# First stage of a two-layer LoRA and dequantised-weight kernel: x blocks first, at even distances

## The chip, the cores and the metric

The kernel runs on one core of a Trainium2 chip. The metric is the device time of one execution in microseconds, as the median over several executions. Beside it stands one execution recorded by the hardware profiler, from which all rows below are read.

## The reference

Eight batches of 512 tokens with 2048 features. Each batch has one LoRA adapter of rank 16 chosen by an index; the result is added to x, and the sum goes through a weight that is the given one plus a weighted sum of eight integer matrices, and is added again.

```python
Bx = einsum('bni,bri->bnr', x, B[ids]); x = x + einsum('bnr,bor->bno', Bx, A[ids])
dW = einsum('i,ijk->jk', scale * wscale, wq) + dot(scale, zp)
db = einsum('i,ij->j', scale * bscale, bq) + dot(scale, zp)
x = x + einsum('bsi,oi->bso', x, weight + dW) + (bias + db)
```

x is (8, 512, 2048) float32, wq is (8, 2048, 2048) int32, weight is (2048, 2048), A is (64, 2048, 16), B is (64, 16, 2048).

## The kernel before

The output is x·V + t·G, where V is the transposed sum weight + dW + identity, t is the block's product with B, and G is A after V. Products are made in float16 as high and low parts (three matmuls for each contraction step of 128), the rank-16 part in bfloat16 parts as one extra "stack product".

Stages. The **first stage** builds the first half of V (1024 output columns: eight weight rows of 128, `ROWS` = 8) and multiplies the first eight blocks of 128 tokens (`FIRST` = 8) by it, in 32 tiles of 256 columns (`STEPS` = 4 groups of 256 columns, eight blocks each). The **main stage** multiplies the other 24 blocks by this half while it builds the second half; then come the second half for batch 0 and, for the rest, products by a seven-multiplication scheme. Only the first stage's order is touched by the change.

A **weight row** costs 16 scaled additions of 128x1024 pieces on VectorE (`v_terms`, L989), fed by 1 MB loads of wq on SyncE's queue (L413) into four places for rows 0 to 3, and into three from row 4. The row is then finished by adding the identity (L994), ScalarE sums absolute values (`v_abs`, L677), VectorE makes a power-of-two scale (`v_scale`, L998 to L1001), ScalarE scales (`v_scaled`, L693), TensorE transposes in four groups (`v_turn`, L1289), ScalarE copies out the high part (L684) and VectorE makes the low part (`v_lo`, L961). GpSimd makes the bias parts (`v_parts`), TensorE spreads the inverse scale (`v_spread`, L1296) and ScalarE stores a bias row (`v_rows`, L702 to L707).

An **x block** goes the same way: 1 MB load on ScalarE's queue (`load_first_x`, L670), `x_abs` (L677, two halves), `x_scale` (L965 to L957 and L1123), `x_scaled` (L721), `x_turn` (L1289 and L684), `x_lo` (L961). Then t of the block: `t` (L1316, L1317), `t_copy`, `t_parts` on GpSimd, `tt`. B and A of the eight adapters come by eight loads each on GpSimd's queue (L510, L513), are scaled, and B is transposed, stored and loaded back batch by batch (`b_out`, `b_load`).

When two weight rows are finished, `g` (L1307) multiplies A by these 256 columns, `g_parts` (L1042 to L1050) splits it on VectorE, and `stacks` on GpSimd issues 20 loads and stores (L527, L532, L389). Eight **tiles** follow: 48 matmuls each (L1374), the stack product (L1383), a copy out by ScalarE (`evacuate`, L742), a product and a store by GpSimd (L540, L542).

The order is written out by hand. Every operation has a planned place in units of one 128x1024 addition (16 units a weight row), in the tables `B_STEPS`, `A_STEPS`, `X_STEPS`, `T_STEPS`, `V_STEPS`, `G_STEPS`, `TILE_STEPS`. `place` puts them in the list `first_steps`, which is sorted by place, and each engine runs its own operations strictly in that order. The transposes share four PSUM banks: a group waits until the low part of the group four before it has been made (`tr_free`). In the text "unit 18.5" is a place in this plan, and `v_lo(1)` is that operation for row 1.

Of the kernel before, what the change touches and what calls it, by code (L numbers as in the profile page):

```python
# [19 lines left out]
def build_program(nc, x, ids, scale, wq, wscale, bq, bscale, zp, lora_a, lora_b, weight, bias, out):  # L20
# [8 lines left out]
    P = 128  # L29
    BATCHES, SEQ, D = x.shape  # L30
# [42 lines left out]
    with ctx:  # L73
# [23 lines left out]
        x_places = [x_nat[:], space[:, 5 * D:6 * D], x_nat[:], space[:, 0:D]]  # L97
        x_places += [x_nat[:], space[:, 0:D], x_nat[:], x_nat[:], x_nat[:]]
        X_OTHER = (1, 3, 5)
# [3 lines left out]
        vt0_rest = vt0[:, 1].rearrange("p s k o -> p (s k o)").bitcast(I32)  # L103
# [51 lines left out]
        sums = sb("sums", [P, 8], F32)  # L155
# [24 lines left out]
        x_in, x_in_other = map(sem, ("x_in", "x_in_other"))  # L180
# [20 lines left out]
        back_in = [sem("back_in0"), sem("back_in1")]  # L201
        out_free = [sem("out_free0"), sem("out_free1")]
# [34 lines left out]
        place(0, BIAS_STEPS + B_STEPS + A_STEPS, 0)  # L237
# [24 lines left out]
        assert count == SETUP_GROUPS  # L262

# [137 lines left out]
        def _(sp):  # L401
            AHEAD = 5

            def load_whole(r, adapters):
                for a in adapters:
# [89 lines left out]
        def _(pool):  # L495
# [40 lines left out]
            def store_tile(dst, n, parity, cols):  # L536

                own = out_sb[:, parity, 0:cols.stop - cols.start]
                pool.wait_ge(acc_free, n + ACC_BANKS + 1)
                pool.tensor_tensor(own, own, v_inv[:, cols], ALU.mult).then_inc(out_ready, 1)  # L540
                pool.wait_ge(out_ready, n + 1)
                pool.dma_start(dst, own).then_inc(out_free[parity], 16)  # L542
# [35 lines left out]
            for kind, i in first_steps:  # L578
# [7 lines left out]
                elif kind == "x_lo" and i == PER_BATCH:  # L586
# [70 lines left out]
            for s in range(2):  # L657
                pool.wait_ge(out_free[s], 16 * (P4_END // 2))
# [5 lines left out]
        def _(act):  # L664
# [3 lines left out]
            def load_first_x(q):  # L668
                done = x_in_other if q in X_OTHER else x_in
# [39 lines left out]
            def x_abs_sums(q, place=x_nat[:]):  # L709
                act.drain()  # L710
                if isinstance(q, int) and q in X_OTHER:
                    act.wait_ge(x_in_other, 16 * (X_OTHER.index(q) + 1))
                elif isinstance(q, int) and q < FIRST:
                    act.wait_ge(x_in, 16 * (q + 1 - sum(other < q for other in X_OTHER)))
                else:
                    act.wait_ge(x_in, 16 * (q + 1 - len(X_OTHER)))
                abs_sums(place, 0, x_abs)
# [19 lines left out]
            def evacuate(n, pair, parity, inv, size):  # L737

                act.wait_ge(tile_done, n + 2)
                if not (isinstance(pair, int) and pair == 0):  # L740
                    act.wait_ge(out_free[parity], 16 * pair)
                act.activation(out_sb[:, parity, 0:size], acc[parity][:, 0:size], ACT.Copy,  # L742
# [14 lines left out]
            load_first_x(1)  # L757

            for kind, i in first_steps:
                g = first_group.get((kind, i))  # L760
                if kind == "b_abs":
# [765 lines left out]
```

## Time and profile before

| | us |
|---|---|
| median of 3 executions (1621.12 to 1626.05) | 1621.9 |
| the profiled execution, by the device | 1625.46 |
| its span in the trace | 1623.8 |
| first stage in the trace (to the first 512-column tile) | 386.6 |

TensorE is busy for 91% of the span, VectorE 60%, ScalarE 33%, GpSimd 23%. In the rows, PE is TensorE's matmul, DVE VectorE, ACT ScalarE, POOL GpSimd; a name with q is a queue or sequencer. Times are microseconds from the start of the span. "idle before" is the time the engine stood still before the group, with what ended it.

### The profile page before, as it was taken

The numbers are of one execution on the slowest core, as the hardware profiler recorded it, in microseconds if no ns is written. First come the engines' busy times: TensorE is split into PE (matmuls) and PEld (weight loads), VectorE is DVE, ScalarE is ACT, GpSimd is POOL, SyncE is SP. The second block draws the span as 40 slices with busy tenths as digits, with TensorE's granted clock in tenths as the row PEclk, the third lists the DMA queues.
The fourth block names the chain that finished last, engine by engine and source line by source line (L and its number), as shares of the span: only waits on it lengthen the run. The fifth ranks groups of instructions, "written<-read, shape, count | busy, mean of one in ns | idle before, by whom it ended". The sixth has DMA issues, their size and how long they took to land.

```text
span 1623.8 us, 22671 instructions
## 1 busy us (share of the span) xinstructions
PE 1485.6 (91%) x8946; PEld 840.3 (52%) x8946; DVE 966.6 (60%) x1578; ACT 527.9 (33%) x832; POOL 371.6 (23%) x539
## 2 busy tenths in 40 slices
PE   0346899999999999999999999999999999999996
PEld 0335788877555555555555554444444444444442
DVE  1787778714554646454545548967656666666650
ACT  0465432322435343434434332222222222222220
POOL 2024463642111111111211111111212122212111
PEclk9767999999999999999999999999999999999998
DMA  9686679885676758585766742312222222322210
GB/s 284 233 337 261 256 300 363 291 317 182 224 260 218 248 207 295 183 297 184 271 225 234 258 159 81 135 46 92 85 90 87 79 85 83 98 95 100 89 62 26
DMA packets 82218, 301.12 MB, mean 185 GB/s; under 512 B 18633, under 2 KB 22171, under 8 KB 62784
## 3 DMA queue, kind: packets, MB, share of 16 engines
q1 hardware_dynamic: 51056, 188.00, 33.2%
q10 hardware_dynamic: 14768, 70.13, 11.7%
q0 software_dynamic: 16288, 41.55, 7.1%
q8 instruction: 70, 1.15, 0.3%
q14 instruction: 36, 0.29, 0.1%
HBM read 226.05 MB, written 73.18 MB: 184 GB/s over the span
## 4 chain that ended last, share of the span: by engine, by line
PE 81%; DMA 6%; DVE 4%; ACT 3%; issue 3%; POOL 1%; DVEq 1%; POOLq 0%; ACTq 0%; SPq 0%
PE acc L1390 32%; PE tr L1455 18%; PE acc L1455 13%; PE acc L1374 7%; PE tr L1289 5%; PE g_ps L1307 2%; ACT xf L677 1%; DMA wq_sb<-in_wq 1%; DMA half<-in_lora_a 1%; DVE v_nat L989 1%; PE misc L1316 1%; PE tr L1461 1%; PE acc L1395 1%; DVE xt L961 1%; DMA bias_stack<-b_row 0%
## 5 line engine op out<-in xcount | busy, mean ns | idle before, releaser
L1390 PE MATMUL acc<-vt,xt 128*128 128x512 f16 x2304 | 524.2, 379 | 0.0
L1390 PEld LDWEIGHTS acc<-vt,xt 128*128 128x128 f16 x2304 | 222.2, 98 | 233.6
L540 POOL TENSOR_TENSOR out_sb<-out_sb,v_inv 128x512 f32<-128x512 f32 (+1 forms) x88 | 92.5, 1052 | 628.0 <-ACT out_sb L742 627.9
L989 DVE SCALAR_TENSOR_TENSOR v_nat<-wq_sb,coef,v_nat 128x1024 f32<-128x1024 int32 x166 | 206.7, 1279 | 3.1 <-DMA wq_sb<-in_wq 3.0
L961 DVE TENSOR_TENSOR xt<-tr,xt 128x512 f16<-128x512 f32 x104 | 71.0, 690 | 170.7 <-ACT xt L684 170.7
L641 POOL TENSOR_TENSOR xt<-xt,v_inv 128x512 f32<-128x512 f32 x56 | 70.7, 1262 | 396.2 <-ACT xt L904 395.6
L1455 PE MATMUL tr<-vt,wq_sb 128*128 128x512 f16 x672 | 149.6, 379 | 0.8 <-issue 0.8
L1455 PE MATMUL acc<-half,wq_sb 128*128 128x512 f16 x672 | 149.6, 379 | 0.0
L1374 PE MATMUL acc<-vt,half 128*128 128x256 f16 x1152 | 131.1, 275 | 1.4 <-ACT out_sb L742 1.4
L1374 PEld LDWEIGHTS acc<-vt,half 128*128 128x128 f16 x1152 | 113.0, 99 | 16.4 <-ACT out_sb L742 2.2
L742 ACT ACTIVATE out_sb<-acc,x_sc 128x512 f32<-128x512 f32 (+1 forms) x80 | 47.9, 600 | 211.3 <-PE acc L1395 125.0
L1455 PEld LDWEIGHTS tr<-vt,wq_sb 128*128 128x128 f16 x672 | 65.6, 98 | 80.6 <-issue 1.3
L1455 PEld LDWEIGHTS acc<-half,wq_sb 128*128 128x128 f16 x672 | 65.7, 98 | 79.4
L684 ACT ACTIVATE xt<-tr 128x512 f16<-128x512 f32 x104 | 60.5, 592 | 99.0 <-PE tr L1289 98.9
L1289 PE MATMUL tr<-ident,x_nat 128*128 128x128 f32 x464 | 71.2, 285 | 18.5 <-ACT x_nat L721 18.4
L1289 PEld LDWEIGHTS tr<-ident,x_nat 128*128 128x128 f32 x464 | 69.5, 193 | 32.5 <-ACT x_nat L721 18.8
L1390 PE MATMUL acc<-half,xt 128*128 128x512 f16 x384 | 84.2, 379 | 0.0
L1239 DVE TENSOR_TENSOR xf<-xf 128x512 f32<-128x512 f32 x56 | 83.9, 1537 | 0.0
L721 ACT ACTIVATE x_nat<-x_nat,x_sc 128x2048 f32<-128x2048 f32 x29 | 58.1, 2002 | 59.8 <-DVE x_sc L957 59.8
L1455 PE MATMUL tr<-half,v_nat 128*128 128x512 f16 x336 | 74.8, 379 | 0.0
L1455 PE MATMUL tr<-vt,x_nat 128*128 128x512 f16 x336 | 74.8, 379 | 0.0
L1455 PE MATMUL acc<-vt,x_nat 128*128 128x512 f16 x336 | 74.8, 379 | 0.0
(197 smaller groups left out, 1858.8 us busy)
## 6 DMA issues: line engine op xcount, KB each, us to landing
wq_sb<-in_wq SPq DMA_DIRECT2D x128, 512.0 KB, 5.3
wq_sb<-in_wq SPq DMA_DIRECT2D x38, 1024.0 KB, 7.9
x_nat<-in_x ACTq DMA_DIRECT2D x29, 1024.0 KB, 7.0
xt_parts<-xt ACTq DMA_DIRECT2D x26, 1024.0 KB
wq_sb<-xt_parts SPq DMA_DIRECT2D x42, 512.0 KB, 4.0
vt<-in_wq SPq DMA_DIRECT2D x16, 1024.0 KB, 8.6
out<-out_sb POOLq DMA_DIRECT2D x56, 256.0 KB, 3.1
out<-xt POOLq DMA_DIRECT2D x56, 256.0 KB, 3.1
```

What stands on the lines that cost most here:

```text
L540: pool.tensor_tensor(own, own, v_inv[:, cols], ALU.mult).then_inc(out_ready, 1)
L641: pool.tensor_tensor(own, own, v_inv[:, cols], ALU.mult).then_inc(pair_mult, 1)
L684: act.activation(dst, group_view(tr[bank]), ACT.Copy).then_inc(hi_done, 1)
L721: act.activation(place, place, ACT.Copy, scale=x_sc[:, scale_slot, 0:1]).then_inc(x_scaled, 1)
L742: act.activation(out_sb[:, parity, 0:size], acc[parity][:, 0:size], ACT.Copy, scale=inv).then_inc(acc_free, 1)
L961: dve.tensor_tensor(dst, group_view(tr[bank]), part_hi, ALU.subtract).then_inc(tr_free, 1)
L989: dve.scalar_tensor_tensor(dst, whole, coef[:, 0, a:a + 1], dst, ALU.mult, ALU.add).then_inc(wq_used, 1)
L1239: dve.tensor_tensor(f_tile(2 + j), f_tile(2 + j), f_tile(j), ALU.subtract).then_inc(prep_step, 1)
L1289: last = pe.transpose(tr[bank][:, i * P:(i + 1) * P], by_tile[:, m * GROUP + i, :], ident[:])
L1374: pe.matmul(bank, xt_first[q][:, px, k, :], v_columns(0, pv, k, step * GP, GP), start=(k == 0 and s == 0), stop=False)
L1390: pe.matmul(bank[:], xt[:, slot, px, k, :], v_columns(half, pv, k, col, TILE), start=(k == 0 and s == 0), stop=False)
L1455: last = pe.matmul(bank[:], x_part[:, px, k, :], v_part(pv, k), start=(start and k == 0 and s == 0), stop=False, skip_group_check=True)
```

## The change

The x blocks' places are given one by one (`X_AT`): every 4 units from unit 1 instead of every 6 from unit 9. B's steps move from units 2 to 11.5 to 13.5 to 22, A's from 3 to 14 to 16.5 to 27. The t's get places of their own (30 to 55), `g` comes 2.2 units earlier, and tiles start at unit 39 with a distance of 3.4 instead of 48.5 with 3; the first tile of a later step comes 8 instead of 14 units after its two rows. x has three places instead of two used in turn, and three blocks are loaded at the start. Finished tiles of the first stage have four places instead of two. The scale of A has a diagonal of its own, each x block's sums have columns of their own, and waits are added on the shared PSUM banks `g_ps` and `misc`.

```diff
-        x_places = [x_nat[:], space[:, 5 * D:6 * D], x_nat[:], space[:, 0:D]]
-        x_places += [x_nat[:], space[:, 0:D], x_nat[:], x_nat[:], x_nat[:]]
+        x_three = [x_nat[:], vt0_rest[:, 2 * D:3 * D].bitcast(F32), vt0_rest[:, 3 * D:4 * D].bitcast(F32)]
+        x_places = [x_three[q % 3] for q in range(FIRST)] + [x_nat[:]]
...
+        out_quarters = out_sb[:].rearrange("p n (h c) -> p (n h) c", h=2)
+        diag_a = sb("diag_a", [P, P], F32)
...
-        X_FIRST_AT, X_EVERY = 9, 6
-        TILE_FIRST_AT, TILE_EVERY, TILE_AFTER_STEP = 48.5, 3, 14
-        BIAS_STEPS = ((1.5, "offsets"), (5.5, "bias_column"))
-        B_STEPS = ((2, "b_abs"), (3.5, "b_scale"), (4, "b_turn"), (8.5, "b_lo"), (9, "b_out"), (11.5, "b_load"))
-        A_STEPS = ((3, "a_abs"), (3.5, "a_sum"), (6, "a_scale"), (6.5, "a_spread"), (8, "a_scaled"), (10, "a_hi"), (14, "a_lo"), (129.5, "a_out"))
+        TILE_FIRST_AT, TILE_EVERY, TILE_AFTER_STEP = 39, 3.4, 8
+        X_AT = (1, 5, 9, 13, 17, 21, 25, 29)
+        T_AT = (30, 33, 36, 39, 46, 49, 52, 55)
+        BIAS_STEPS = ((4.5, "offsets"), (8.5, "bias_column"))
+        B_STEPS = ((13.5, "b_abs"), (15, "b_scale"), (15.8, "b_turn"), (18.5, "b_lo"), (18.6, "b_out"), (22, "b_load"))
+        A_STEPS = ((16.5, "a_abs"), (17, "a_sum"), (20, "a_scale"), (20.5, "a_spread"), (22, "a_scaled"), (24, "a_hi"), (27, "a_lo"))
+        A_OUT_AT, B_MORE_AT = 130, 39.1
         X_STEPS = ((0, "x_abs"), (1.8, "x_scale"), (2.25, "x_scaled"), (3.69, "x_turn"), (6.75, "x_lo"))
-        T_STEPS = ((7.05, "t"), (9.57, "t_copy"), (9.77, "t_parts"), (11.67, "tt"))
+        T_STEPS = ((0, "t"), (0.9, "t_copy"), (1.1, "t_parts"), (2.8, "tt"))
-        G_STEPS = ((8.9, "g"), (11, "g_parts"), (12.5, "stacks"))
+        G_STEPS = ((6.7, "g"), (8.8, "g_parts"), (10.3, "stacks"))
...
         for q in range(FIRST):
-            place(X_FIRST_AT + X_EVERY * q, X_STEPS + T_STEPS, q)
+            place(X_AT[q], X_STEPS, q)
+            place(T_AT[q], T_STEPS, q)
...
                 act.wait_ge(tile_done, n + 2)
-                if not (isinstance(pair, int) and pair == 0):
-                    act.wait_ge(out_free[parity], 16 * pair)
+                if n < MAIN_N0:
+                    own = out_quarters[:, n % 4]
+                    if n >= 4:
+                        act.wait_ge(first_out[n % 4], 16 * (n // 4))
...
             load_first_x(0)
             load_first_x(1)
+            load_first_x(2)
...
-                    if i + 2 < FIRST - 1:
-                        if i + 2 == X_OTHER[1]:
-                            act.wait_ge(a_lo, 1)
-                        load_first_x(i + 2)
+                    if i + 3 < FIRST:
+                        load_first_x(i + 3)
```

## Rows read from the trace of the kernel before

**Rows 1.** Stretches of the stage, by weight row: PE, PEld, DVE, ACT, POOL busy, clock, DMA.
```profile
76.40:112.00 35.60, 15.06 (x153) 13.49 (x154) 32.77 (x59) 24.67 (x39) 8.64 (x21) 0.62 0.81 321
112.00:156.50 44.50, 22.75 (x221) 19.60 (x220) 34.15 (x58) 25.43 (x42) 19.55 (x40) 0.73 0.73 293
156.50:197.30 40.80, 36.06 (x341) 32.11 (x340) 30.59 (x49) 19.84 (x34) 14.86 (x34) 0.87 0.67 254
260.30:288.40 28.10, 25.55 (x231) 22.70 (x230) 25.76 (x33) 8.01 (x13) 15.27 (x24) 1.00 0.89 348
316.10:386.60 70.50, 66.53 (x614) 58.76 (x613) 9.96 (x26) 18.11 (x32) 24.84 (x48) 0.98 0.66 248
```

**Rows 2.** Timeline of TensorE: start, length, line, operation, idle before.
```profile
154.77 7.98 PE L1374 MATMUL acc<-vt,xt 128*128 128x256 f16 x48
179.84 5.75 PE L1374 MATMUL acc<-vt,half 128*128 128x256 f16 x48
269.30 2.03 PE L1289 MATMUL tr<-ident,half 128*128 128x128 f32 x16
274.49 5.40 PE L1307 MATMUL g_ps<-vt,half 128*128 128x256 f16 x48 [1.17 <-ACT b_row L705]
327.61 1.97 PE L1289 MATMUL tr<-ident,half 128*128 128x128 f32 x16
386.61 5.34 PE L1390 MATMUL acc<-vt,xt 128*128 128x512 f16 x24
```

**Rows 3.** Stretch from the third tile to row 7's transposes, same columns as rows 1.
```profile
179.80:327.60 147.80, 142.03 (x1301) 126.00 (x1301) 115.24 (x138) 47.40 (x83) 77.16 (x127) 1.00 0.86 327
```

**Rows 4.** Timeline of VectorE.
```profile
10.49 2.48 DVE L989 SCALAR_TENSOR_TENSOR v_nat<-wq_sb,coef,v_nat 128x1024 f32<-128x1024 int32 x2 [0.16 <-issue]
19.27 0.23 DVE L1062 CAST xf<-xf 128x128 f32<-128x128 int32 x1 [6.30 <-DMA xf<-in_bias]
41.13 0.16 DVE L1086 TENSOR_TENSOR tot<-sums 128x1 f32<-128x1 f32 x1 [18.59 <-ACT xf L677]
103.25 2.48 DVE L961 TENSOR_TENSOR half<-tr,half 128x512 f16<-128x512 f32 x4
108.03 0.15 DVE L965 TENSOR_TENSOR tot<-sums 128x1 f32<-128x1 f32 x1
109.14 0.15 DVE L1123 COPY x_inv<-x_sc 128x1 f32<-128x1 f32 x1
111.74 0.32 DVE L994 TENSOR_TENSOR half<-half,ident 128x128 f32<-128x128 f32 x1
315.85 0.29 DVE L994 TENSOR_TENSOR half<-half,ident 128x128 f32<-128x128 f32 x1
```

**Rows 5.** Loads of x blocks 0 and 1 at the start: issue and time to landing.
```profile
L670 ACTq DMA_DIRECT2D x_nat<-in_x x1: 500/500/500, 4.2 to 4.2; - x1
DMA to landing us min/median/max: 26.9/26.9/26.9
...
L670 ACTq DMA_DIRECT2D half<-in_x x1: 595/595/595, 4.8 to 4.8; - x1
DMA to landing us min/median/max: 35.6/35.6/35.6
```

**Rows 6.** Timeline of ScalarE: x block 3 from its sums to its last copy.
```profile
104.37 1.06 ACT L677 ACTIVATE xf<-half 128x1024 bf16<-128x1024 f32 x1
109.14 2.00 ACT L721 ACTIVATE half<-half,x_sc 128x2048 f32<-128x2048 f32 x1 [2.41 <-DVE x_sc L957]
114.92 0.60 ACT L684 ACTIVATE half<-tr 128x512 f16<-128x512 f32 x1 [0.26 <-PE tr L1289]
```

**Rows 7.** Chain that ended last, in order of time: start, length, what.
```profile
330.61 8.07 DMA bias_stack<-b_row
...
342.44 6.86 DMA g_st<-xf
```

**Rows 8.** Waits of TensorE from 130 to 330 us: total, times, longest.
```profile
PE acc L1374 <- ACT out_sb L742: 0.9, 2, 0.5
```

More of the change, by code:

```diff
@@ L201, in build_program @@
         back_in = [sem("back_in0"), sem("back_in1")]
+        bias_ok = sem("bias_ok")
+        first_out = [sem(f"first_out{n}") for n in range(4)]
         out_free = [sem("out_free0"), sem("out_free1")]
@@ L235, in place @@
             first_steps.extend((start + at, kind, i) for at, kind in steps)
-        place(0, BIAS_STEPS + B_STEPS + A_STEPS, 0)
+        place(0, BIAS_STEPS + B_STEPS + A_STEPS + ((A_OUT_AT, "a_out"), (B_MORE_AT, "b_more")), 0)
         for r in range(ROWS):
@@ L262, in build_program, with x_sums_at, g_ps_free, misc_free @@
         assert count == SETUP_GROUPS
+        def x_sums_at(q):
+            return 8 + 2 * q if q < FIRST else 0
+        g_ps_users = [("bias", 0)] + [s for s in first_steps if s[0] in ("a_spread", "v_spread", "g")]
+        misc_users = [s for s in first_steps if s[0] in ("a_sum", "t")]
+        def g_ps_free(eng, kind, i):
+            before, n = g_ps_users[g_ps_users.index((kind, i)) - 1]
+            if before == "bias":
+                eng.wait_ge(bias_ok, 1)
+            elif before == "a_spread":
+                eng.wait_ge(a_scaled, 1)
+            elif before == "v_spread":
+                eng.wait_ge(v_row, n + 1)
+            else:
+                eng.wait_ge(g_free, n + 1)
+        def misc_free(eng, kind, i):
+            at = misc_users.index((kind, i))
+            if at:
+                before, n = misc_users[at - 1]
+                if before == "a_sum":
+                    eng.wait_ge(a_diag, 1)
+                else:
+                    eng.wait_ge(tt_ok, n + 1)
         X_PLACE = len(whole_places) - 1
@@ L541, in store_tile @@
                 pool.wait_ge(out_ready, n + 1)
[L542 removed]
+                pool.dma_start(dst, own).then_inc(done, 16)
             def t_parts(q):
@@ L585, in _ @@
                     load_bt(0)
-                elif kind == "x_lo" and i == PER_BATCH:
+                elif kind == "b_more":
                     pool.wait_ge(t_done, PER_BATCH)
@@ L668, in load_first_x @@
             def load_first_x(q):
-                done = x_in_other if q in X_OTHER else x_in
+                done = x_in_place[q % 3] if q % 3 else x_in
                 act.dma_start(x_places[q], x_v[q]).then_inc(done, 16)
@@ L710, in x_abs_sums @@
                 act.drain()
[L711 to L714, printed above, removed]
-                else:
-                    act.wait_ge(x_in, 16 * (q + 1 - len(X_OTHER)))
-                abs_sums(place, 0, x_abs)
+                if q < FIRST and q % 3:
+                    act.wait_ge(x_in_place[q % 3], 16 * (q // 3 + 1))
+                elif q < FIRST:
+                    act.wait_ge(x_in, 16 * (q // 3 + 1))
+                else:
+                    act.wait_ge(x_in, 16 * (q - FIRST + X_NAT_FIRST + 1))
+                abs_sums(place, x_sums_at(q), x_abs)
             def x_to_scale(q, scale_slot, place=x_nat[:]):
@@ L739, in evacuate @@
                 act.wait_ge(tile_done, n + 2)
[L740 to L742 removed]
+                if n < MAIN_N0:
+                    own = out_quarters[:, n % 4]
+                    if n >= 4:
+                        act.wait_ge(first_out[n % 4], 16 * (n // 4))
+                else:
+                    own = out_sb[:, parity, 0:size]
+                    if n < MAIN_N0 + 2:
+                        for q in range(4):
+                            act.wait_ge(first_out[q], 16 * (MAIN_N0 // 4))
+                    else:
+                        act.wait_ge(out_free[parity], 16 * (pair - MAIN_N0 // 2))
+                act.activation(own, acc[parity][:, 0:size], ACT.Copy,
                                scale=inv).then_inc(acc_free, 1)
@@ L1292, in v_spread @@
             def v_spread(r, pieces):
-                if pieces:
+                if pieces is None:
+                    g_ps_free(pe, "v_spread", r)
+                else:
                     pe.wait_ge(g_free, pieces)
```

36 lines of the change are left out of this document (23 added, 13 removed).

## The prediction

> **What bounds the kernel now.** I read the stretches by weight row first [rows 1]. The clock and busy columns show two different halves of the first stage. Up to 156.5 us VectorE is the busy one (32.8 of 35.6 us, 34.2 of 44.5) and TensorE does half as much, at a granted clock of 0.62 and 0.73, that is mostly at its 1.2 GHz level. From the third tile on TensorE is the busy one: 142.0 of the 147.8 us until it starts row 7's transposes [rows 3], at clock 1.00. VectorE finishes row 7 at 315.85 [rows 4], and TensorE reaches its transposes only at 327.61 [rows 2]. The scaled row is ready earlier: 315.85 and 0.3 for the identity, 2.4 for the sums behind up to 2 of a copy, 1.7 for the scale, 2.0 for the scaling is about 324. So the stage ends as it does because tiles started late and then ran nearly without a gap: 179.84 (tile 2), 327.61 (last tile of step 2 done), 386.61 (main stage). The last 59.0 us are row 7's transposes, `g`, and eight tiles, with 66.5 of 70.5 us busy [rows 1]. The main stage and what follows, 1623.8 - 386.6 = 1237.2 us, is not edited. The question is therefore when tile 2 starts, and whether the rows can keep up behind it.
>
> **The start.** Today VectorE waits 6.3 us for the bias data and 18.6 us for B's sums (until 41.13) [rows 4]. In the change nothing of B stands before unit 13.5, but x_scale(0) stands at unit 2.8. x block 0 lands at 4.24 + 26.9 = 31.1 [rows 5], its sums take 2.4 (two of 1.06 with their reads [rows 6]), so the scale starts at 33.6. Before it VectorE has the terms of two loads, 10.5 to 15.5. One wait of 18 us takes the place of two of together 25, and VectorE goes on at about 34.8 instead of 42. The third x load joins the queue of the first two. The row shows block 1 landing at 4.8 + 35.6 = 40.4, with SyncE's and GpSimd's loads under way beside it. I take 41.5 for it, when ScalarE wants it, and about 50 for block 2, wanted at 51.5: both just in time. The Trainium skill, "DMA: Bandwidth & Descriptors", section "Issuing engines are not separate DMA queues", says that loads from different engines end on the same 16 DMA engines and interleave; by it the third block delays B, A and the wq pieces. The late landings of rows 5 agree, and it would make B some 4 us later, which is hidden here because B is wanted 25 us later than before.
>
> **The x blocks.** This is the term I weigh most. In ScalarE's order x_turn(q) at 4q+4.69 stands ahead of x_abs(q+1) at 4q+5, so a block is one chain: sums 2.4, x_scale on VectorE 1.2 (108.03 to 109.3 [rows 4]), scaling 2.0, and from there to the last high copy 4.4 (111.14 to 115.52 [rows 6], TensorE's transposes at its low level). That is 10.0 us a block. VectorE's work in the same four units is two pairs of terms 4.95, the scale 1.2, the low part 2.5: 8.7 us. So every 4 units last 10.0 instead of 8.7, and VectorE waits for ScalarE. Before, with 6 units, VectorE's 11.1 hid the chain.
> On that chain B, A and row 0 also lie now. b_abs costs 1.3 net (2.4, of which 1.2 lie beside x_scale(3)). B's turn stands ahead of x_turn(3), and its four banks come free only at b_lo (unit 18.5): scaling 2.0, turn and copies 4.4, a_abs 1.9 (I take all passes over 128x2048 at 1.9 to 2.0), v_abs(0) 2.4, less what x_turn(3) had taken anyway, is +7.2. The same again at v_turn(0), unit 20.2, ahead of x_turn(4): its banks wait for v_lo(0) at 22.5, and ahead of that on VectorE stand two pairs of terms and a_scaled: +11.9. a_hi adds 1.9. Sum 22.3. x_abs(7) then ends at 31.1 + 7 x 10.0 + 2.4 + 22.3 = 125.8, and row 1 at about 126, where it was finished at 111.74 [rows 4]. By then seven blocks are scaled instead of four, so VectorE has some 15 us of work behind it that it had before it. Row 0 comes earlier (64 against 76).
>
> **First tiles.** After row 1 come x_scale(7), x_lo(6), x_lo(7), v_scale(1), and four pairs of terms: 1.2 + 5 + 1.7 + 9.9 = 18, v_lo(1) 2.5: 146.6. `g` is 48 matmuls of 128x256 as a tile is; the first tile took 7.98 at the mixed clock [rows 2], I take 7 for each: `g` to 153.6, tile 0 to 160.6, tile 1 to 166. Its stack product waits for g_parts (155.7), six issues of GpSimd (3) and the landing (6.9 [rows 7]): 166 as well. The bias row (8.1 to landing [rows 7]) leaves at 144 and is no later. Tile 2 starts at 166.3 instead of 179.84: 13.5 us earlier.
>
> **From there to the end.** TensorE's list between tile 2 and row 7's transposes was 147.8 us [rows 3]. Two x turns go out of it (2 x 1.9), row 2's turn and spread come in (2.5), t's come in (net 2), and I add 4: tiles of a step now all stand before the transposes of the next odd row, so TensorE idles between turn and `g` every time, as it did at 271.3 to 274.49 less the spread, 2.5 us [rows 2]; before, at `g` of step 1, a tile lay between. 152.5. So row 7's transposes start at 166.3 + 152.5 = 318.8 against 327.6. Do the rows keep up? Row 2: 20 us of terms (16 x 1.24), 5 for two low parts, 1.2, 4.2 for row 1's scale and low part, 2.2 for g_parts, 5 waiting for `g`: 37.5, 163.5. Row 3: 26.5, 190. Rows 4 to 7 run at 28.1 as row 6 did [rows 1] plus 2 us at each g_parts and some 5 at v_lo(3), where VectorE now waits for TensorE, 309 to 311; scaled at 319. Both arrive together. The last 59.0 us stay. First stage 386.6 - 8.8, rounded to 8 for the places where the two now meet: 378.6.
>
> **Edits taken at nothing.** Four places for finished tiles: TensorE waited 0.9 us for an evacuation up to 330 us [rows 8], so at most 1 to 2 us come back, and none is lost, as place and store are else the same. The diagonal of A, the sum columns and the added bank waits: what is waited for is in the plan at least one step of TensorE earlier; 0, at worst 1 us. b_more moves to unit 39.1 and lets t(4) go without its wait; tiles hide it either way. The last x load into the wq place now waits for block 6 instead of 7, long before row 4 wants it.
>
> **Rivals.** (a) *The plan's distance holds.* If the x chain overlaps better (TensorE at its high level, transposes in 2 us [rows 2] instead of 3.7, so 8.7 a block, and the two bank waits hidden in part), x_abs(7) ends 9 to 15 us earlier, and tile 2 starts 25 to 28 us earlier instead of 13.5. VectorE then bounds: row 1 at 112 to 115, row 2 37.5 less the wait, row 3 26.5 and four rows of 28.1 give 286 to 292 for row 7 where it was 315.85. Gain 20 to 26. For it: busy VectorE time is all that bounded this part. Against: clock 0.62 where TensorE was used more thinly than it would have to be [rows 1].
> (b) *The gain is given back.* Tile 2 is early, but TensorE and VectorE, at 54 and 56 us for a pair of rows, now wait for each other in turn: at v_turn one way, at v_lo and g_parts the other. Each idle of 2 to 3 us, six times instead of two, takes 10. Also the clock could fall in them: the first tile, issued among waits, took 7.98, `g` later 5.40 for the same 48 matmuls [rows 2]. Result within 3 us of before.
> (c) *Slower.* The bank waits at x_turn(3) and x_turn(4) hold ScalarE, which holds x_abs, which holds VectorE at x_scale, and with it the terms that free wq's places. If this costs 20 more than the 22 counted, row 1 is finished at 146 or later and tile 2 at 186. It decides from row 1 at about 140 us on, where tile 2 no longer comes earlier. At 146: tile 2 is 6 late, and the added 4 of idle bring about +9. For it: the row shows x0 at 31.1 with two loads and not three, and every engine runs in strict order. Against: no single wait counted above is over 6 us after the first, and for 20 more each of the eight blocks would have to be 2.5 us longer than block 3 was [rows 6].
>
> **Numbers.** Forecast, gain 3 to 15, most likely 8: 0.42. (a) 0.22. (b) 0.20. (c) 0.16. The profiled execution would come to 1625.5 - 8 = 1617.5; the median of before is 3.6 below its profiled execution, so the predicted median is 1621.9 - 8 = 1614. The range runs from most of (a), -25, to the mild part of (c), +4: 1597 to 1626. The likeliest case alone is 1607 to 1619. A change under 0.3% (4.9 us) can't be told from none. Faster by more: 0.35 of the forecast, 0.22 of (a), 0.03 of (b), 0.60. Slower: most of (c), 0.13. Same: 0.27.
>
> **What would show it.** x_scale(0) at 33 to 34; row 0 finished near 64 and row 1 near 126; VectorE waiting some 5 us before x_scale(4) and before x_scale(5); first tile near 154; third near 166; row 7's transposes near 319, main stage near 378, and from there 1237 us as before. Row 1 finished near 112 speaks for (a), after 140 for (c). Third tile early but transposes of row 7 after 324 is (b).

## The result, and the profile after

The changed kernel takes 1637.5 us in the median of 5 executions (1632.8 to 1639.9), the kernel before 1623.2 in the same session (5, 1621.1 to 1626.1): ratio 1.0067 with an interval of 1.0049 to 1.0084, 8 to 14 us slower. The prediction was 1614 with a range to 1626. The profiled execution took 1632.8 us (span 1630.2) where that of before took 1625.46: 7.3 us of the loss are in the pair of traces that is read here; the changed kernel's profiled execution was the fastest of its five, 4.7 us below its median, so the rest has no trace of its own. The main stage starts at 394.0 for 386.6, and behind it stand 1236.2 us for 1237.2. The loss is all in the first stage.

Stretches of the changed kernel between the ends of weight rows 0, 1, 2 and 3, then row 6, then from row 7 to the main stage; columns as in [rows 1]:

```profile
64.60:128.00 63.40, 27.44 (x165) 25.78 (x165) 44.61 (x85) 44.46 (x61) 1.91 (x7) 0.70 0.57 218
128.00:162.70 34.70, 21.95 (x232) 19.56 (x233) 30.42 (x48) 12.44 (x24) 13.66 (x32) 0.80 0.69 271
162.70:206.80 44.10, 40.29 (x430) 34.22 (x429) 24.11 (x28) 11.14 (x26) 28.93 (x62) 0.92 0.59 228
267.70:299.20 31.50, 25.00 (x209) 22.15 (x208) 25.97 (x33) 8.33 (x13) 17.56 (x27) 0.89 0.82 310
325.90:394.00 68.10, 63.72 (x591) 56.93 (x589) 10.47 (x26) 18.04 (x31) 24.41 (x48) 0.97 0.68 256
```

Row 1 takes 63.4 us instead of 35.6, since the x blocks lie in it, and VectorE is idle for 18.8 of them. Row 2 is short (34.7 for 44.5). Row 3 is where the plan breaks: 44.1 us with 20.0 of VectorE idle, for 40.8 with 10.2 idle before. Row 6 takes 31.5 for 28.1, and TensorE's granted clock is 0.89 in it where it was 1.00.

Timeline of TensorE in the changed kernel:

```profile
147.48 5.40 PE L1360 MATMUL g_ps<-vt,half 128*128 128x256 f16 x48 [2.15 <-DVE vt L1010]
154.20 5.40 PE L1431 MATMUL acc<-vt,xt 128*128 128x256 f16 x48
162.55 0.26 PE L1376 MATMUL misc<-ident_b,t_st 128*99 128x128 bf16 x1 [2.95 <-POOL t_st L600]
162.65 7.07 PE L1431 MATMUL acc<-vt,xt 128*128 128x256 f16 x48
171.90 0.39 PE L1440 MATMUL acc<-g_st,t_t 99*128 99x256 bf16 x2 [2.19 <-DMA g_st<-xf]
172.94 7.07 PE L1431 MATMUL acc<-vt,half 128*128 128x256 f16 x48
...
278.43 3.68 PE L1340 MATMUL tr<-ident,half 128*128 128x128 f32 x16 [5.40 <-ACT half L733]
283.89 5.40 PE L1360 MATMUL g_ps<-vt,half 128*128 128x256 f16 x48 [1.10 <-DVE vt L1010]
...
337.58 3.36 PE L1340 MATMUL tr<-ident,half 128*128 128x128 f32 x16 [2.58 <-ACT half L733]
...
394.00 5.34 PE L1447 MATMUL acc<-vt,xt 128*128 128x512 f16 x24
```

The first tile starts at 154.2 (154.77 before), the stack products at 171.9, tile 2 behind them at 172.9 where it was 179.84 [rows 2]: 7 us early. Row 7's transposes start at 337.58, where they started at 327.61: 10 us late. So between tile 2 and row 7 a lead of 7 becomes a lag of 10.

Timeline of VectorE in the changed kernel:

```profile
33.23 0.16 DVE L1015 TENSOR_TENSOR tot<-sums 128x1 f32<-128x1 f32 x1 [17.73 <-ACT xf L717]
85.25 0.16 DVE L1015 TENSOR_TENSOR tot<-sums 128x1 f32<-128x1 f32 x1 [6.33 <-ACT xf L717]
106.73 0.16 DVE L1015 TENSOR_TENSOR tot<-sums 128x1 f32<-128x1 f32 x1 [5.11 <-ACT xf L717]
127.73 0.29 DVE L1044 TENSOR_TENSOR half<-half,ident 128x128 f32<-128x128 f32 x1
176.11 0.16 DVE L1048 TENSOR_TENSOR tot<-sums 128x1 f32<-128x1 f32 x1 [8.59 <-ACT xf L717]
189.64 2.48 DVE L1010 TENSOR_TENSOR vt<-tr,vt 128x512 f16<-128x512 f32 x4 [6.62 <-ACT vt L724]
198.18 2.48 DVE L1039 SCALAR_TENSOR_TENSOR half<-wq_sb,coef,half 128x1024 f32<-128x1024 int32 x2 [3.63 <-DMA wq_sb<-in_wq]
325.63 0.64 DVE L1044 TENSOR_TENSOR half<-half,ident 128x128 f32<-128x128 f32 x1
```

x_scale(0), x_scale(4) and x_scale(5) with their waits, and the end of row 1. Then three waits within 31 us (from 167.5 to 198.2): for row 2's sums, for row 2's transposes, and for a wq load. Row 7 ends at 325.6, 9.8 us later than before [rows 4].

The same two stretches as the prediction's sum, changed kernel: tile 2 to row 7's transposes, and the first `g` to the main stage.

```profile
172.90:337.60 164.70, 149.60 (x1378) 131.56 (x1374) 120.99 (x147) 51.23 (x91) 82.88 (x145) 0.96 0.78 297
...
147.50:394.00 246.50, 224.01 (x2088) 197.09 (x2089) 146.57 (x184) 65.26 (x119) 121.02 (x211) 0.96 0.76 292
```

And the kernel before from its first `g` to the main stage:

```profile
139.70:386.60 246.90, 227.06 (x2076) 200.21 (x2073) 151.95 (x206) 78.49 (x138) 115.45 (x204) 0.96 0.76 287
```

This is the shortest account of the result in these two traces. The first `g` starts 7.8 us later than before (147.5 for 139.7), and from there to the main stage both kernels need the same 246.5 to 246.9 us. TensorE is idle for 22.5 us of it in the changed kernel and for 19.9 before. The idle that the new places removed came back elsewhere. The waits of TensorE from 140 to 380 us, changed kernel (total, times, longest):

```profile
PE tr L1340 <- ACT half L733: 10.5, 3, 5.4
PE g_ps L1360 <- DVE vt L1010: 4.6, 3, 2.1
PE misc L1376 <- POOL t_st L600: 3.2, 2, 2.9
```

and the largest of the kernel before:

```profile
PE misc L1316 <- DVE half L961: 5.4, 1, 5.4
PE tr L1289 <- ACT v_nat L693: 5.0, 2, 4.7
```

The x block that TensorE waited 5.4 us for is gone. In its place it waits at the transposes of rows 3, 5 and 7 (2.54, 5.40, 2.58) and at `g` behind them.

### The profile page after: what moved, and what is told of

The parts are those of the page before. It is cut to its first block, busy times and chain, and to the rows that moved or that the text cites. A ratio compares the mean times of both kernels' runs of the same rounds, so it can differ in the third digit from the quotient of the medians.

```text
span 1630.2 us, 22686 instructions
## 1 busy us (share of the span) xinstructions
PE 1490.1 (91%) x8946; PEld 844.5 (52%) x8946; DVE 964.4 (59%) x1578; ACT 529.2 (32%) x832; POOL 366.0 (22%) x539
## 4 chain that ended last, share of the span: by engine, by line
PE 83%; DVE 4%; ACT 4%; DMA 3%; issue 2%; POOL 1%; DVEq 1%; ACTq 0%; SPq 0%; POOLq 0%
PE acc L1447 33%; PE tr L1512 18%; PE acc L1512 13%; PE acc L1431 8%; PE tr L1340 5%; PE g_ps L1360 2%; ACT xf L717 2%; DMA x_nat<-in_x 2%; DMA wq_sb<-in_wq 1%; DVE v_nat L1039 1%; PE misc L1369 1%; PE tr L1518 1%; PE acc L1452 1%; DVE xt L1010 1%; PE misc L1370 1%
## 5 line engine op out<-in xcount | busy, mean ns | idle before, releaser
L1512 PE MATMUL tr<-vt,wq_sb 128*128 128x512 f16 x672 | 149.6, 379 | 0.8 <-issue 0.8
L1512 PE MATMUL acc<-half,wq_sb 128*128 128x512 f16 x672 | 149.6, 379 | 0.0
L717 ACT ACTIVATE xf<-x_nat 128x1024 bf16<-128x1024 f32 x54 | 57.1, 1057 | 46.9 <-DMA x_nat<-in_x 44.1
```

The source lines that it names most:

```text
L717: s = act.activation(junk, src[:, h * PIECE:(h + 1) * PIECE], ACT.Abs, bias=c0[:] if done is v_abs else 0.0, accum_out=sums[:, col + h:col ...
L1512: last = pe.matmul(bank[:], x_part[:, px, k, :], v_part(pv, k), start=(start and k == 0 and s == 0), stop=False, skip_group_check=True)
```

## The experiments

Every ratio is to the kernel before on the same chip, each from 4 to 12 executions. The columns behind the ratio are times in us from the profiled execution alone: the start of the first `g`, the ends of weight rows 2 and 7, the start of the main stage. One execution differs from the median of its kernel by up to 5 us, so small differences between these columns say little. "Idle" is TensorE's from the first `g` to the main stage, where it was read. A letter such as "theory O" or "rival X" is a name that the expectations give to an explanation.

| kernel | ratio (95%) | first g | row 2 | row 7 | main stage | idle |
|---|---|---|---|---|---|---|
| before | 1 | 139.7 | 156.2 | 315.9 | 386.6 | 19.9 |
| changed | 1.0067 (1.0049, 1.0084) | 147.5 | 162.4 | 325.6 | 394.0 | 22.5 |
| x_only | 1.0032 (1.0019, 1.0045) | 149.6 | 163.5 | 324.4 | 393.2 | |
| tiles_only | 1.0004 (0.9990, 1.0017) | 135.4 | 152.9 | 317.0 | 385.5 | |
| t3_early | 1.0003 (0.9992, 1.0014) | 147.1 | 164.5 | 321.4 | 389.9 | 18.8 |
| t3_ahead8 | 1.0015 (1.0005, 1.0025) | 148.1 | 163.0 | 319.4 | 387.4 | 22.0 |
| tiles_ahead8 | 0.9955 (0.9941, 0.9968) | 133.0 | 150.6 | 310.3 | 378.7 | 20.4 |

### The change in two halves

`x_only` has the new x, B, A, bias and t places with the old tile and `g` places; `tiles_only` the reverse.

```diff
 # x_only
-        TILE_FIRST_AT, TILE_EVERY, TILE_AFTER_STEP = 39, 3.4, 8
-        G_STEPS = ((6.7, "g"), (8.8, "g_parts"), (10.3, "stacks"))
+        TILE_FIRST_AT, TILE_EVERY, TILE_AFTER_STEP = 48.5, 3, 14
+        G_STEPS = ((8.9, "g"), (11, "g_parts"), (12.5, "stacks"))
 # tiles_only
-        X_AT = (1, 5, 9, 13, 17, 21, 25, 29)
-        T_AT = (30, 33, 36, 39, 46, 49, 52, 55)
+        X_AT = tuple(9 + 6 * q for q in range(8))
+        T_AT = tuple(9 + 6 * q + 7.05 for q in range(8))
```

> The changed kernel with the old places for tiles (48.5, 3, 14) and for g (8.9, 11, 12.5), x, B, A and t as changed. Theory O (order on ScalarE: the evacuations of tiles 0 and 1, which wait for the stack loads, stand ahead of v_abs(2), so VectorE stands 8.6 us at v_scale(2) and 6.6 at v_lo(2)): here v_abs(2) at unit 48.5 stands ahead of them again, row 3 is done by 192 to 197 instead of 206.5, and the time is 1612 to 1622, at or below the kernel before. Rival X (the x blocks' chain on ScalarE, row 1 16 us late, is the loss): row 1 at 127 as in the changed kernel, row 3 after 203, time 1630 to 1640.

> The changed kernel with the old places of x (every 6 units from 9), B, A, bias and t; tiles and g as changed, four tile places and three x places kept. Theory O: evacuation of tiles 0 and 1 stands ahead of v_abs(2) here too, so VectorE waits at v_scale(2) for the stack loads; row 1 at 112 as before, row 3 not earlier than before (197) and the time 1623 to 1635. Rival X: without the dense x chain nothing is lost; earlier tiles bring 5 to 10 us, 1612 to 1619.

Measured: 1630.7 us (1.0032) and 1625.6 us (1.0004). In `x_only` rival X came true (row 3 at 203.3, time in its range), in `tiles_only` theory O's figures did (row 3 at 197.7, 1625.6), so neither explanation covers both. Neither half brings anything. The x half alone costs 3 to 7 us, the tile half nothing, and together they cost 8 to 14: the two halves disturb each other. In `x_only` TensorE stood still for 6.8 us until 169.9, for the parts of t(4) from GpSimd, which there stood behind the stack loads.

### ScalarE's order at row 2, and GpSimd's

Row 2's sums stood behind the evacuation of the first tile (ScalarE waited 9.1 us, until 172.2, for the stack product, and VectorE 8.59 for the sums). `vabs_first` puts the sums ahead of it. `t3_early` puts the t's of the first four blocks up to 0.8 units earlier. `stacks_first` leaves those of blocks 0 to 2 and puts only the last steps of t(3), `t_parts` and `tt`, behind the stack loads.

```diff
 # vabs_first: v_abs(2) at unit 41.7 instead of 48.5
 # t3_early
-        T_AT = (30, 33, 36, 39, 46, 49, 52, 55)
+        T_AT = (29.5, 32.4, 35.3, 38.2, 46, 49, 52, 55)
```

> The changed kernel with one operation moved: v_abs(2) at unit 41.7 instead of 48.5, ahead of the evacuation of tile 0 on ScalarE. Theory O: v_abs(2) ends near 165, VectorE's 8.6 us at v_scale(2) fall to 0, part of the 6.6 at v_lo(2) stays (it waits for TensorE behind tiles 2 and 3); row 3 some 8 us earlier than 206.5, main stage 4 to 8 us earlier than 393.2, time 1626 to 1632. Rival X: within 2 us of the changed kernel, about 1636.

> The changed kernel with t(0) to t(3) at 29.5, 32.4, 35.3, 38.2 instead of 30, 33, 36, 39, so that t(3) is ahead of g(0) on TensorE and its parts ahead of VectorE's additions on GpSimd. Theory P (GpSimd's six small operations for t(3) took 7.2 us instead of 1.9, at 155.3 to 162.4, beside VectorE's additions, and held back the stack loads): they end before 155, stacks issue from 156 instead of 162.4, tile 1's stack product at 165 to 166 instead of 171.9, v_scale(2) waits 6 us less, time 4 to 7 us under the changed kernel. If the parts are slow wherever they stand, nothing changes.

> The changed kernel with t_parts(3) and tt(3) alone moved behind the stacks (units 42.4 and 43.8 instead of 40.1 and 41.8); t(3) itself stays at 39 behind g(0). It parts the two things that t3_early did at once. Theory P1 (what counts is that GpSimd's slow small operations stand in front of the stack loads): stacks issue from 156 instead of 163.5, the stack product of tile 1 at 166 instead of 171.9, time about 1626, as t3_early gave. Rival P2 (what counts is t(3) on TensorE ahead of g): the time stays at the changed kernel's 1636.

`vabs_first`: 1634.3 us, 1.0061 (1.0043 to 1.0080). VectorE's wait of 8.59 went, and the next one, for row 2's transposes, grew from 6.62 to 16.39:

```profile
192.22 2.48 DVE L1010 TENSOR_TENSOR vt<-tr,vt 128x512 f16<-128x512 f32 x4 [16.39 <-ACT vt L724]
```

ScalarE's order was not the cause. TensorE was late behind its stack products, and each wait of VectorE only shows at which operation it meets that.

`t3_early`: 1625.5 us, 1.0003. By the ratios it gets back 10 us of the 11; the main stage starts 4 us earlier in its trace. GpSimd's timeline in the changed kernel shows what stood in the way:

```profile
155.27 1.24 POOL L590 TENSOR_TENSOR t_f<-t_both 128x16 f32<-128x16 f32 x1
156.48 1.20 POOL L592 CAST t_st<-x_sc 128x3 bf16<-128x3 f32 x1
157.63 1.28 POOL L594 CAST t_st<-t_f 128x48 bf16<-128x48 f32 x1
...
162.44 1.07 POOL L564 DMA_DIRECT2D g_st<-bias_stack  x2
163.50 5.76 POOL L569 DMA_DIRECT2D g_st<-xf  x12
```

and beside it VectorE's:

```profile
155.17 2.47 DVE L1039 SCALAR_TENSOR_TENSOR v_nat<-wq_sb,coef,v_nat 128x1024 f32<-128x1024 int32 x2
157.56 4.86 DVE L1039 SCALAR_TENSOR_TENSOR v_nat<-vt,coef,v_nat 128x1024 f32<-128x1024 int32 x4
```

In `t3_early` the same operations:

```profile
147.99 0.23 POOL L590 TENSOR_TENSOR t_f<-t_both 128x16 f32<-128x16 f32 x1
148.18 1.21 POOL L592 CAST t_st<-x_sc 128x3 bf16<-128x3 f32 x1
149.33 0.22 POOL L594 CAST t_st<-t_f 128x48 bf16<-128x48 f32 x1
...
150.42 1.07 POOL L564 DMA_DIRECT2D g_st<-bias_stack  x2
157.62 4.82 POOL L569 DMA_DIRECT2D g_st<-xf  x10 [6.13 <-DVE xf L1100]
```

Six operations on 3 to 48 columns take 7.2 us (155.27 to 162.4) beside VectorE's additions of 128x1024, about one of GpSimd's for each of VectorE's (1.2 us both), and 2.4 us in `t3_early`, where VectorE was idle after 149.3. The same six took 0.2 us each in the changed kernel from 145.5 to 146.9, beside VectorE's low parts, which read one input from PSUM:

```profile
146.10 0.22 POOL L596 TENSOR_TENSOR t_rest<-t_f,t_st 128x16 f32<-128x16 f32 x1
144.86 2.48 DVE L1010 TENSOR_TENSOR vt<-tr,vt 128x512 f16<-128x512 f32 x4
```

So it is the additions, and not a busy VectorE as such, that stretch them. The Trainium skill, "GPSIMD Engine Reference", section "1. Specifications", says that GpSimd's SBUF interfaces are shared with VectorE and contended by its instructions with two inputs in SBUF. The trace agrees: an operation took 0.2 us beside the low parts and 1.1 to 1.3 beside the additions. The 7.2 us held the stack loads, issued from 163.5 instead of 157.6, and TensorE waited for both, 2.95 us for t(3) and 2.19 for the loads.

`stacks_first`: 1632.3 us, 1.0040 (1.0025 to 1.0055), about 4 of the 11 us, between what P1 and P2 expected. The stack loads were issued from 155.9 and the stack products started at 165.3, but then TensorE waited 3.56 us for t(3), and in its trace the main stage starts at 394.3, no earlier than in the changed kernel. So the stack loads' place on GpSimd's queue is worth some 4 us by the ratios, and the rest comes only when t(3) is out of the stretch, and not merely behind the stacks.

### g_parts, and SyncE's queue

After `t3_early` VectorE still waited some 5 us at each `g_parts`. One edit puts `g_parts` behind one more addition:

```diff
-        G_STEPS = ((6.7, "g"), (8.8, "g_parts"), (10.3, "stacks"))
+        G_STEPS = ((6.7, "g"), (10.2, "g_parts"), (10.3, "stacks"))
```

> t3_early with g_parts at 10.2 instead of 8.8 units after the two rows, one pair of additions later on VectorE. Theory G (the rest of the gain is given back because g now follows v_lo at once and VectorE stands 5.1 to 5.7 us at each g_parts, three times, after which a wq load comes late as well, 4.2 us at 252): the waits at g_parts fall to 2.5 to 3 us, from g(1) to g(2) 58 to 60 us instead of 64.5, main stage at 382 to 385 instead of 389.9, time 1617 to 1621. Rival D (the rows are bound by the loads of wq whatever VectorE waits for): the waits turn into waits for wq, time within 2 us of t3_early's 1625.5.

> tiles_only (old places of x, B, A and t, new ones of tiles and g) with g_parts at 10.2 instead of 8.8. Theory G: waits at g_parts 3.4 to below 1, main stage at 380 to 383 instead of 385.5, time 1619 to 1623, under the kernel before. Rival D: as tiles_only, 1625.5.

Both are slower than without, by 8 and 9 us, which neither theory G nor rival D expected: 1634.2 us, 1.0052 (1.0039 to 1.0065), and 1634.0, 1.0062 (1.0047 to 1.0077). The waits at `g_parts` went, and waits for wq loads of 3.3 to 4.9 us, three to five of them, stood in their place, with TensorE waiting for the stack loads besides (4.9 us in three waits in `t3_gparts`). That raised the question what holds the loads. SyncE's waits from 140 to 345 us in the kernel before:

```profile
SPq L428 <- PE tr L1289: 40.5, 4, 18.8
```

in the changed kernel:

```profile
SPq L465 <- PE tr L1340: 56.1, 5, 24.9
```

The weight row r+1 is asked for behind five of row r's eight wq loads, and it waits for v_turn(r-1). The last three loads of the row stand behind it in the queue, so a late TensorE makes late loads. The next runs ask for the weight row last:

```diff
-            AHEAD = 5
+            AHEAD = 8
```

> The changed kernel with one number changed: in SyncE's loop the weight row r+1 is asked for behind all eight wq loads of row r, not behind the first five. Theory S (SyncE's order): the weight load waits for v_turn(r-1); in the changed kernel tiles stand ahead of that product on TensorE, so the wait is long (24.9 us in all at it against 18.8 before) and the last three wq loads of the row start behind it, which VectorE then waits for (3.63 us in row 4's part at 198.18, 4.48 at 259.64). With the number 8 these waits go and row 7 ends 6 to 12 us earlier than 325.6: 1626 to 1632 us against 1637. The rival D (the loads themselves are too many for their time, whatever their order): the waits stay within 1 us and the time within 2 us of 1637; or the weight row now comes late at the row's start, a wait at v_scale or v_lo of the next row in place of these.

> The changed kernel with t_parts and tt three units earlier (1625.5 us, row 7 at 321.4, main stage at 389.9) and with the weight load behind all eight wq loads of its row. Theory S: the wq wait of 4.21 us at 252.8 goes and what followed it; row 7 ends at 309 to 315, main stage from 379 to 384, 1615 to 1620 us: below the kernel before. Rival D: within 2 us of 1625.5.

> The kernel before with the new tile and g_parts places only (1625.6 us, a 4.63 us wait for wq at 252) and with the weight load behind all eight wq loads. Theory S: that wait goes; 1617 to 1621 us. Rival D: within 2 us of 1625.6.

> The kernel before with the weight load behind all eight wq loads. It has wq waits of 3.7 and 2.7 us itself. Theory S: 1618 to 1623 us, as fewer tiles stand ahead of v_turn there. Rival D: within 2 us of 1623, or slower where the weight row now comes late at a row's start.

(`t3_early`, on which `t3_ahead8` is built, moves the t's by 0.5 to 0.8 units, not by three as the expectation says.)

Measured, in the same order: 1.0068 (1.0054 to 1.0083), 1.0015, 0.9955, and 0.9987 (0.9977 to 0.9998). In the kernel before, the edit alone brings 0.3 to 4 us, where SyncE had that wait as well. With the x blocks at their old places and the tiles early the expectation held: 1617.7 us, about 8 us less than `tiles_only`, and faster than both kernels. SyncE's wait all but went there:

```profile
SPq L465 <- PE tr L1340: 0.7, 1, 0.7
```

With the x blocks first it failed. In `after_ahead8` SyncE's wait fell from 56.1 to 7.0 us and VectorE's waits for wq, from 140 to 345 us, from 13.5 to 6.4, and VectorE waited 10 us more for the sums of weight rows instead (25.2 for 15.2). In `t3_ahead8` row 3 ended 5.9 us earlier (192.5 for 198.4), and at the end of row 3 VectorE lost it again:

```profile
206.91 0.16 DVE L1048 TENSOR_TENSOR tot<-sums 128x1 f32<-128x1 f32 x1 [9.32 <-ACT xf L717]
```

because ScalarE stood before an evacuation:

```profile
203.69 0.47 ACT L791 ACTIVATE out_sb<-acc,x_sc 128x256 f32<-128x256 f32 x1 [4.71 <-PE acc L1440]
```

Row 3 ends at the same time as in `tiles_ahead8` (191.7), but the first stack product there is at 151.4 and here at 164.3. VectorE's lead has no use while TensorE is 13 us behind with the tiles. In these runs the queue order costs time where TensorE was not already behind. That this is the reason is read from the traces and was not tested by itself.

> tiles_ahead8 (1617.7 us) with VectorE's g_parts at unit 10.2 of the row for 8.8, behind one more wq term of four instructions. With the weight load behind five of eight wq loads the same edit took the waits at g_parts (3.4 us each) and made new ones for wq, 8.5 us slower in sum. Theory S (the new waits came of SyncE's order alone): now the g_parts waits go and none comes, 1611 to 1616 us. The rival D (wq, or the stack products that stand behind g_parts, is late by itself): 1621 to 1627 us.

1620.8 us, 0.9971 (0.9957 to 0.9984), beside 0.9955 without the `g_parts` edit. Of the 9 us that this edit cost before some 3 are left, so SyncE's order made most of them, but the gain that theory S expected did not come: from 140 to 345 us VectorE waited 4.7 us less at `g_parts` (9.4 for 14.1), and 3.1 more for the sums of weight rows and 4.5 more at v_lo.

### What keeps the x blocks from gaining

`t_spread` puts the last four t's nearly at the places they had in the kernel before (41.2, 46.1, 52.1, 58.1 for 46, 49, 52, 55), on top of `t3_ahead8`. `x45` gives the first five x blocks half a unit more (1, 5.5, 10, 14.5, 19, 23, 27, 31). `vabs3` puts row 3's sums ahead of the seventh tile's evacuation.

> t3_ahead8 (the changed kernel with t's of the first four blocks three units earlier and the weight load last in its row; 1628.0 us, main stage at 387.4) with the other four t's spread over the rows as in the kernel before: units 41.2, 46.1, 52.1, 58.1 for 46, 49, 52, 55. Theory C (crowding: the changed kernel has no t beside the x blocks any more, so all eight stand in the rows that have tiles and stack products, three of them between 174 and 198 us, 5 to 7 us of GpSimd each beside VectorE, with 3.3 us of idle TensorE at 190 and an evacuation at 203.7 that the sums of row 4 stood behind, 9.3 us of VectorE): the waits at 190 and 206.9 shrink by 4 to 8 us, row 4 ends at 224 to 228 and the time is 1619 to 1624 us. The rival X (the x blocks put first cost this by themselves, since TensorE has less work beside them and the tiles are late): within 2 us of 1628.

> t3_ahead8 (1628.0 us) with the x blocks at units 1, 5.5, 10, 14.5, 19, 23, 27, 31 for 1, 5, 9, ... 29. Theory X (a distance of 4 units gives VectorE 8.7 us of work for a chain of 10.0 us through ScalarE and TensorE, and the waits of 4.5, 6.3, 5.1 us before x_scale in the first 110 us are lost for good): with half a unit more for the first five the three waits shrink by 1 to 5 us in sum, row 2 and row 7 end 2 to 5 us earlier, 1623 to 1626 us. The rival: the waits are those of the two turns of B and row 0 in the chain and stay; within 2 us of 1628.

> t3_ahead8 (1628.0 us) with row 3's sums one place earlier in ScalarE's order, ahead of the evacuation of the seventh tile (at 203.7 us in that trace, where VectorE waited 9.3 us and TensorE then 2.5 us for the scaled row). If ScalarE's order is what costs: VectorE's wait at 206.9 is 5 to 7 us shorter, TensorE's 2.5 us at 211.6 are gone, 1623 to 1626 us. If TensorE's list of tiles bounds this stretch (as it did when row 2's sums were put ahead of an evacuation): only the 2.5 us, or the wait moves to v_lo(3); 1626 to 1629 us.

`t_spread`: 1632.2 us, 1.0035 (1.0022 to 1.0049): slower, both expectations missed. t(4) came beside the stack loads and TensorE waited 3.44 us for it at 169.3: the case of t(3) once more. `x45`: 1626.6 us, 1.0007 (0.9999 to 1.0016). Row 1 ended 3.2 us earlier (125.1 for 128.3), row 2 0.6, row 7 1.9 later. The waits before x_scale(4) and (5) shrank from 6.33 and 5.11 to 3.15 and 2.46. What VectorE gained in the x blocks it had in part lost again at `g_parts` (4.87 us until 152.9, for 3.20). The gain beside `t3_ahead8`, 1.3 us, is within the intervals. `vabs3`: 1627.6 us, 1.0014 (1.0005 to 1.0023), no change. VectorE's wait of 9.32 became 4.53 at the sums and 5.05 at the transposes behind them, and TensorE's 2.54 stayed.

The last pair of runs aims at TensorE's largest new wait. At rows 3, 5 and 7 the eighth tile ends, ScalarE evacuates it (0.47 us) and only then scales the row (2.09).

```diff
-            place((r + 1) * PIECES, V_STEPS, r)
+            place((r + 1) * PIECES, [({"v_scale": 2.4, "v_scaled": 2.5}.get(kind, at) if r in (3, 5, 7) else at, kind) for at, kind in V_STEPS], r)
```

> tiles_ahead8 (ratio 0.9955, 1617.7 us) with v_scale and v_scaled of rows 3, 5 and 7 at units 2.4 and 2.5 behind the row's end for 3.5 and 3.6, that is ahead of the evacuation of the eighth tile in ScalarE's order. At each of these turns TensorE idles 2.55 to 2.58 us in every kernel with the new tile places (at 202.7, 262.1, 322.9 here): the eighth tile ends, ScalarE evacuates it (0.47) and only then scales the row (2.09). Theory E (that order is an added cost of the change): the three idles go, main stage 5 to 8 us earlier, 1610 to 1613 us. The rival R (the scale comes late from the row's sums, so scaling can't start much sooner, or TensorE's gain is given back at g, where it waits for v_lo): within 3 us of 1617.7.

> The changed kernel (ratio 1.0067 to 1.0068) with the same edit of v_scale and v_scaled for rows 3, 5 and 7. Its idles at the turns are 2.54, 5.40 and 2.58 us. Theory E: 5 to 9 us less than 1637, ratio about 1.002 to 1.004. Rival R: within 3 us of 1637.

1619.2 us, 0.9944 (0.9930 to 0.9958), and 1636.3 us, 1.0058 (1.0041 to 1.0074), so within 2 us of their bases 0.9955 and 1.0067. Rival R held: ScalarE now waited for the scale itself, 5.9 and 9.0 us in three waits in the two kernels, so the scaling could hardly start sooner. TensorE's waits from 140 to 380 us in `tiles_scaled`:

```profile
PE g_ps L1349 <- POOL b_three L616: 7.7, 4, 2.6
PE tr L1340 <- ACT half L733: 5.8, 3, 2.4
```

In `tiles_ahead8` these two were 2.2 and 7.7. The row's chain from sums to `g` runs through ScalarE, TensorE and GpSimd's bias parts, and TensorE has nothing else in its list to do meanwhile. The wait at the transposes became 1.9 us shorter and the one for the bias parts 5.5 longer.

### Four places for finished tiles

`two_places` is the changed kernel with two places for tiles of the first stage.

> The changed kernel with two places for finished tiles of the first stage instead of four. If the four places bring nothing, as forecast: within 2 us of the changed kernel (1636). If they carry the shorter last part of the stage (51.4 us from g(3) to the main stage instead of 55.1), the time is 3 to 4 us longer.

1641.9 us, 1.0107 (1.0090 to 1.0123), against 1.0067: the four places are worth 0.4%, about 6 us (the two intervals leave 1 to 12). The main stage started at 400.9. From 140 to 380 us, ScalarE's wait for stores and the two waits of TensorE that grew:

```profile
ACT out_sb L791 <- DMA out<-out_sb: 29.1, 5, 7.7
PE g_ps L1360 <- DVE vt L1010: 6.2, 4, 2.5
PE tr L1340 <- ACT v_nat L733: 3.4, 2, 2.3
```

The kernel before has that wait of ScalarE too, 22.1 us in four, and the changed kernel has none. TensorE does not wait at the evacuation itself (1.4 us, as before) but at what ScalarE does behind it.

## Why the prediction was wrong, point by point

**Right.** The first 150 us came as worked out: x_scale(0) at 33.2 (33 to 34), row 0 at 64.3 (64), the waits before x_scale(4) and (5) of 6.3 and 5.1 (some 5), row 1 at 127.7 (126), row 2 at 162.4 (163.5), first tile at 154.2 (154), and 1236 us after the stage. Rival (a), the plan's distance, and rival (c), row 1 after 140, both fell. The first tile's 154 is in part luck: `g` was put at 7 us from 146.6 and took 5.40 from 147.48, with another 1.3 us of small products and a wait behind it.

**Tile 2, 166.3 forecast, 172.9 measured.** The sum put the stack product at 166: g_parts, six issues of GpSimd and the landing. The step that failed first is that it left out what stood ahead of them on GpSimd's queue: t_parts(3) at unit 40.1, which `stacks` at 42.3 has to follow. And it took small operations of GpSimd at nothing, where they took 7.2 us. In `t3_early`, without that, the stack products started at 165.4 and the stage was 4 us shorter, the time 10 us. This is the best shown part of the loss. The sum beside it, "I take 7 for each", ended tile 1 at 166 with 5.4 us for it; 7 would have given 167.6, and tile 1 took 7.07.

**From tile 2 to row 7's transposes, 152.5 forecast, 164.7 measured.** The forecast was the old 142.0 us busy and 5.8 idle [rows 3], plus some 5. Measured are 149.6 busy and 15.1 idle. In the busy part the tiles are the same 1078 matmuls, at 121.3 us for 119.9; 81 transposes took 12.8 for 10.0 (80), t's 4.0 for 1.4, `g` and the spreads 14.3 for 13.2. So only some 3 us are more work, as an estimate from these counts, and the other 5 are the same products run slower. The clock is in it: the transposes at 278.43, behind 5.4 us of idle, took 3.68 us where those of [rows 2] took 2.03, and the stretch's granted clock was 0.96 for 1.00. In the idle part the added 4 us, for idle "between turn and `g`", had one of two gaps only. There is one ahead of the transposes as well. It is 2.5 us at rows 3 and 7, since ScalarE evacuates the last tile and then scales the row, and 5.4 at row 5, where ScalarE stood 2.74 us of it waiting for VectorE's scale. `after_scaled` shows that it can't simply be reordered away.

**Do the rows keep up?** Row 3 at 190 was forecast, 206.5 measured, row 7 at 309 to 311 and 325.6. The only waits priced were 5 us for the first `g` in row 2 (3.2 measured), 2 at each g_parts and "some 5 at v_lo(3)". Row 3 was given none, and it had 8.6 us at row 2's sums, 6.6 at its transposes and 3.6 for wq. The last was named in no step: the weight load that waits for v_turn on SyncE's queue [the listing's load_weight], although it makes every lateness of TensorE a lateness of wq. In the changed kernel it is no part of the loss that can be measured: `after_ahead8` took it away, and the time stayed (1.0068 for 1.0067). With the old x places it is about 8 us.

**The last stretch, 59.8 forecast, 56.4 measured,** 3.4 us less. With the two above (6.6 and 12.2) that is the 15.4 us between 378.6 and 394.0.

**Four places, "at most 1 to 2 us".** Mis-sized: about 6 us. The row it was read from [rows 8] showed TensorE's waits at evacuations only, and the cost goes through ScalarE, which stood 22.1 us before stores in the kernel before, with the row's scaling behind it. The sign helped the change, so without this term it would have lost more.

**Which rival.** What was named as the sign of (b) is what came: tile 2 early and row 7's transposes after 324. (b) had the mechanism, TensorE and VectorE waiting in turn, and the clock falling in the waits. It had 10 us of idle, and held the result to within 3 us of before. The slower side was given 0.13, through a mechanism, (c), that did not occur; that (b) could go on past zero was not considered.

**The underlying misreading.** The prediction took the stage as tile 2 plus a list that stays. From the first `g` on, the seven orders of the table need 239 to 250 us (the other runs up to 259, in `tiles_gparts`), and idle removed at one wait was found at another: 22.5, 18.8, 22.0 and 20.4 us of idle in four of them.

```profile
147.10:389.90 242.80, 223.99 (x2054) 196.71 (x2055) 146.65 (x184) 64.67 (x118) 117.79 (x211) 0.95 0.77 295
```

is that stretch in `t3_early`, and in `t3_ahead8` and `tiles_ahead8`:

```profile
148.10:387.40 239.30, 217.32 (x2054) 192.31 (x2055) 146.46 (x184) 64.25 (x118) 122.81 (x211) 0.99 0.78 293
```

```profile
133.00:378.60 245.60, 225.25 (x2100) 199.77 (x2101) 156.33 (x215) 83.17 (x144) 114.85 (x203) 0.98 0.76 286
```

In these two kernels with the x blocks first the stretch is 3 to 6 us shorter than in `tiles_ahead8` (146.5 us of VectorE's work against 156.3), but its start is 14 us later (147 or 148 against 133), as the x blocks that row 1 then has to carry are not needed by the first `g`. `tiles_ahead8`, the kernel before with the new tile and `g` places, three x places, four tile places and the weight load last, is the fastest but for `tiles_scaled`, which can't be told from it: 0.45% faster than the kernel before.

What stays open: the 8 us of gain that were forecast did not come even where the 10 us of `t3_early` were back, and for that the runs show where the waits went, but none shows an order with the x blocks first that gains. The main stages at 389.9 and 387.4 in `t3_early` and `t3_ahead8` come from one execution each, and `t3_early`'s was 2.4 us above its median, so they don't contradict ratios of 1.0003 and 1.0015.

## What to carry to other kernels

Before a product is moved earlier, walk each queue that it depends on, the small operations on GpSimd and the loads on SyncE too, and ask what now stands ahead of it. Each was worth 8 to 10 us in one order here, though neither engine was a busy one. Where two engines wait for each other in turn, an idle that is removed is a gain only after the next meeting point is checked, and the time at which the bounding engine starts its list (here the first `g`) is a better measure of an order than the gaps in it. Move first what the first consumer needs: x blocks that only later tiles need delayed the two weight rows that everything needs.

## What the runs showed of the hardware

GpSimd's operations on 3 to 48 columns took 0.2 us while VectorE was idle or made low parts (one input in PSUM), and 1.1 to 1.3 us beside VectorE's additions with two inputs in SBUF, whatever their size: about one addition each (1.24 us). The 5.4 us of idle before row 5's transposes in the changed kernel was followed by transposes of 3.68 us instead of 2.03, with the next `g` back at 5.40. After 2.5 us of idle the same 16 transposes took anything from 2.08 us (row 3 in `t3_early`) to 3.54 (row 3 in `tiles_ahead8`).
